# A two-layer graph network: a pair's store and load moved in SP's program, two tiles' variances moved from ACT to DVE

## The chip, the cores and the metric

The kernel runs on one core of a Trainium2 chip. The metric is the device time of one execution in microseconds, as the median of several runs. Five engines take part: TensorE (PE; PEld is its weight load), VectorE (DVE), ScalarE (ACT), GpSimd (POOL) and SyncE (SP, which here only issues transfers).

## What is computed

There are 50,000 nodes and 25,000 edges sorted by target. Two layers run one after the other, each behind a residual and a layer norm. Cut to what matters:

```python
# layer 0: relational messages x[src] * weight, through 8 basis matrices mixed by edge type
agg  = segment_sum(h[src] * norm, etype * N + dst)
x    = layernorm(x + relu(einsum(agg, W_rel) + h_bias + x @ loop_weight))
# layer 1: i = src, j = dst
msg  = x[j] + (edge_attr @ We + be)
h    = (1 + eps) * x + segment_sum(msg, i)
out  = relu(h @ W1 + b1) @ W2 + b2
out  = (out - mean(out)) * rsqrt(var(out) + 1e-5) * gamma + beta    # inner norm
x    = layernorm(x + out)                                          # outer norm
```

## The kernel before, in words

The program is written engine by engine; the order on each engine is the order of its function, and semaphores tie the engines together. Three stages follow each other. `stage1` (basis products of L1282 from 107.5 to 785 us) makes the relational messages, `stage2` (L1382, 801.6 to 1109 us) is the node side of layer 0, and `stage3` (from SP's first L633 at 1116.0 us to the end) is layer 1 with both norms. The change touches `stage3` alone.

`stage3` works in steps. Step i of an engine handles several groups at once, each at its own lag: `node_group(k, u, lag)` names group i - lag, with i = 6k + u. A node group is 4 tiles of 128 nodes, and there are 98 groups; an edge group is 256 edges, again 98. Edges travel in pairs of groups (`m2_pairs`, three slots in the tensor `xg`), since one transfer moves two groups. In loop form six steps make one turn of `Fori`.

An edge group's way, by lag:
- SP loads the pair's rows of `edge_rows` (L633), 72 KB, into the slot.
- PE, lag 2: transposes the attributes (L1416, waits `edges_loaded`), ACT copies (L1588), PE multiplies with `we_sb` (L1459).
- POOL, lag 3: two indirect gathers of x1 rows (L803).
- DVE, lag 4: adds the two (L1186, `m2_summed`).
- SP, lag 5 of the pair's second group: stores the pair into `sum_rows` (L627), 264 KB, `m2_stored`.

The same slot then takes a new pair, so L633 waits in L632 for the pair's own store. A node group's way:
- SP, lag 9: reads four window starts (`window_starts`, a register load, once for two groups), issues four loads of 66 KB from `sum_rows` (L584), then the x1 rows of 256 KB (L458), which wait for `xb3`. In odd steps it first waits for the store of the pair that ends at lag 7.
- DVE, lag 11: one-hot matrix (`make_hot`, L1106). PE, lag 12: sums (L1447, L1449). ACT copies (L1611). PE, lag 13: W1 (L1437). ACT: relu (L1594). PE, lag 14: W2 (L1425, L1428) into `bank[6 + s]`, `o3`.
- Lag 14, inner norm. W2 and b2 are centred beforehand, so a row's variance is its mean square. ACT squares tiles 0 and 1 with an accumulating activation (L1577, `squared3`); DVE takes tiles 2 and 3 by `bn_stats` and `bn_aggr` (L1196, L1207), after it has waited for `squared3`. ACT takes the root of all variances (L1604), DVE the reciprocal (L1223).
- Lag 15, outer norm: DVE scales by gamma (L1177), adds the residual (L1191), `bn_stats` and `bn_aggr` of 4 tiles (L1201, L1212). POOL makes residual plus beta (L813, lag 14).
- ACT, lags 16 and 17: normalises (L1508) and stores `out` (L1566).

SP's step in the source ends with these two conditions: the first guards the store of pair (i-6, i-5), the second the load of pair (i, i+1), both in even steps:

```python
if ok and cu % 2 == 1:
    sp.wait_ge(m2_summed, c + 1)
    ...
if valid(k, u, NG, U) and u % 2 == 0:
    need(sp, m2_stored[u // 2], 16 * k)
```

`reused` gives windows, node rows and one-hot matrices one tensor, which the profile calls marks; `seeds` holds POOL's residual plus beta.

Of the kernel before, what the change touches and what calls it, by code (L numbers as in the profile page):

```python
# [5 lines left out]
def gnn_two_layers(  # L6
# [35 lines left out]
    f32 = mybir.dt.float32  # L42
# [3 lines left out]
    ACT = mybir.ActivationFunctionType  # L46
    AX = mybir.AxisListType

    P = 128
    N, D = x.shape  # L50
# [3 lines left out]
    T = 4  # L54
    GP = T * P
    NG = -(-N // GP)
# [13 lines left out]
    MC = D + 4  # L70
# [3 lines left out]
    ONE = EATTR + ED  # L74
    M2C = D + EC
    LEAD = 2
    SQUARED = 2
    QR = ET // 2
    QC = 2 * P
    QREST = E - (QR - 1) * QC  # L80
# [8 lines left out]
    U = 6  # L89
# [9 lines left out]
    with ctx:  # L99
# [3 lines left out]
        def sem(name):  # L103
            return ctx.enter_context(nc.semaphore(name))
# [121 lines left out]

        lhs_t = sb("lhs_t", [P, 2, GP])
        act_t = sb("act_t", [P, 2, GP])
        squares = srcs[:, 0, :].bitcast(f32).rearrange("p (t d) -> p t d", t=T)
        ea_t = sb("ea_t", [ED + 1, 2, 2 * P])  # L230
        st = sb("st", [P, 2, T, 6])
        st2 = sb("st2", [P, 2, T, 6])
# [140 lines left out]
        sd3 = sem("sd3")  # L373
        rstd3 = sem("rstd3")
        norm3 = sem("norm3")
        squared3 = sem("squared3")
        scaled3 = sem("scaled3")
        y3 = sem("y3")
        st3a = sem("st3a")
# [4 lines left out]
        def need(eng, s, value):  # L384

            if not (isinstance(value, int) and value <= 0):
                eng.wait_ge(s, value)
# [18 lines left out]
        def valid(k, u, count, U=U1):  # L406
            return not isinstance(k, int) or 0 <= U * k + u < count

        def node_group(k, u, lag):


            k, u = back(k, u, lag, U)
            return k, u, U * k + u, valid(k, u, NG, U)
# [39 lines left out]
        def fours_of(rows):  # L453
            return rows.rearrange("(p j) d -> p j d", j=4)
# [28 lines left out]
        def _(sp):  # L483
# [118 lines left out]
            held = [None]  # L602

            def stage3(k, u):
                pk, pu, p, ok = node_group(k, u, 7 + LEAD)
                if ok:
                    if isinstance(p, int) and p == 0:
                        for s in range(2):
                            sp.wait_ge(rows_stored[s], stored2(s))
                        sp.wait_ge(m2_stored[0], 16)  # L610
                    ck, cu, c, ok = node_group(k, u, 7)
                    if ok and cu % 2 == 0:
                        sp.wait_ge(m2_stored[cu // 2], 16 * (ck + 1))
                        sp.sem_inc(wait_passed, 1)
                    need(sp, sum3, p - U + 1)
                    if u % 2 == 0 or isinstance(p, int) and p == 0:
                        held[0] = window_starts(1, p, 1 if u % 2 or last(pk, pu) else 2)
                    load_windows(held[0][-T:] if u % 2 else held[0][0:T], mwin[:, pu, :, :], sum_rows,
                                 windows_loaded[pu])
                    need(sp, xb3, p - U + 1)  # L620
                    sp.sem_inc(wait_passed, 1)
                    load_nodes(sp, pk, pu, x1_rows, nodes_loaded[pu])
                ck, cu, c, ok = node_group(k, u, 5)
                if ok and cu % 2 == 1:
                    sp.wait_ge(m2_summed, c + 1)
                    sp.sem_inc(wait_passed, 1)
                    sp.dma_start(fours_of(sum_rows[bass.ds(COMPACT + (c - 1) * 2 * P, GP), :]),  # L627
                                 m2_pairs[:, cu // 2, :, 0:MC]).then_inc(m2_stored[cu // 2], 16)
                if valid(k, u, NG, U) and u % 2 == 0:
                    c = U * k + u  # L630
                    need(sp, m2_stored[u // 2], 16 * k)
                    sp.sem_inc(wait_passed, 1)  # L632
                    sp.dma_start(m2_pairs[:, u // 2, :, D:M2C], fours_of(edge_rows[bass.ds(c * 2 * P, GP), :]))\  # L633
                        .then_inc(edges_loaded[u // 2], 16)

            each(sp, NG, 2 * U, stage3, U)
            for s in range(2):
# [182 lines left out]
        def _(dve):  # L820
# [347 lines left out]
            def stage3(k, u):  # L1168
                in_k, in_u, inner, inner_ok = node_group(k, u, 14)
                out_k, out_u, outer, outer_ok = node_group(k, u, 15)  # L1170
                m = u % 2
                if outer_ok:

                    dve.wait_ge(rstd3, outer + 1)
                    need(dve, out_done, outer - 1)
                    for j in range(T):
                        ins = dve.scalar_tensor_tensor(out=y[:, out_u % 2, j, :],  # L1177
                                                       in0=bank[6 + out_u % 2][:, j * D:(j + 1) * D],
                                                       scalar=rstd[:, 1 - m, 1, j:j + 1], in1=gamma_sb[:, :],
                                                       op0=ALU.mult, op1=ALU.mult)  # L1180
                    ins.then_inc(scaled3, 1)
                ck, cu, c, ok = node_group(k, u, 4)
                if ok:
                    dve.wait_ge(eam3, c + 1)
                    dve.wait_ge(x1_gathered[cu], 32 * (ck + 1))
                    dve.tensor_tensor(m2(cu)[:, :, 0:D], m2(cu)[:, :, 0:D], m2_banks[cu % 2], ALU.add)\  # L1186
                        .then_inc(m2_summed, 1)
                if outer_ok:
                    dve.wait_ge(scaled3, outer + 1)
                    dve.wait_ge(xb3, outer + 1)  # L1190
                    dve.tensor_tensor(y[:, out_u % 2, :, :], y[:, out_u % 2, :, :], xb[:, out_u % 3, :, :], ALU.add)\  # L1191
                        .then_inc(y3, 1)
                if inner_ok:
                    dve.wait_ge(squared3, inner + 1)
                    for j in range(SQUARED, T):
                        ins = dve.bn_stats(st[:, m, j, :], bank[6 + in_u % 2][:, j * D:(j + 1) * D])  # L1196
                    ins.then_inc(st3a, 1)
                if outer_ok:
                    dve.wait_ge(y3, outer + 1)
                    for j in range(T):  # L1200
                        ins = dve.bn_stats(st2[:, m, j, :], y[:, out_u % 2, j, :])  # L1201
                    ins.then_inc(st3b, 1)
                if inner_ok:
                    dve.wait_ge(st3a, inner + 1)
                    dve.sem_inc(wait_passed, 1)
                    for j in range(SQUARED, T):
                        ins = dve.bn_aggr(mv[:, m, 1, j, :], st[:, m, j, :])  # L1207
                if outer_ok:
                    dve.wait_ge(st3b, outer + 1)
                    dve.sem_inc(wait_passed, 1)  # L1210
                    for j in range(T):
                        ins = dve.bn_aggr(mv[:, m, 0, j, :], st2[:, m, j, :])  # L1212
                if inner_ok or outer_ok:
                    ins.then_inc(mv3, 1)
                pk, pu, p, ok = node_group(k, u, 11)
                if ok:
                    dve.wait_ge(windows_loaded[pu], 64 * groups_of(pu) + 64 * (pk + 1))
                    make_hot(p, pu, sum3, DCOL, mwin, hot3)
                if inner_ok or outer_ok:

                    dve.wait_ge(sd3, inner + 1)
                    need(dve, out_done, inner - 2)
                    dve.reciprocal(rstd[:, m, :, :], sd[:, m, :, :]).then_inc(rstd3, 1)  # L1223
                    dve.wait_ge(rstd3, inner + 1)
                    dve.scalar_tensor_tensor(out=shift[:, m, 0, :].unsqueeze(2), in0=mv[:, m, 0, :, 0:1],  # L1225
                                             scalar=-1.0, in1=rstd[:, m, 0, :].unsqueeze(2),
                                             op0=ALU.mult, op1=ALU.mult).then_inc(norm3, 1)
# [238 lines left out]
        def _(act):  # L1466
# [92 lines left out]
            def stage3(k, u):  # L1559
# [10 lines left out]
                    act.wait_ge(norm3, n + 2)  # L1570
                    normalise(nu, 1 - u % 2, nu % 2, range(HALF), out_half)
                q, inner_ok = node_group(k, u, 14)[2:]
                if inner_ok:

                    act.wait_ge(o3, q + 1)
                    for j in range(SQUARED):
                        ins = act.activation(squares[:, j, :], bank[6 + u % 2][:, j * D:(j + 1) * D], ACT.Square,  # L1577
                                             scale=D ** -0.5, accum_out=mv[:, u % 2, 1, j, 1:2])
                    ins.then_inc(squared3, 1)
                if norms:  # L1580
                    normalise(nu, 1 - u % 2, nu % 2, range(HALF, T), out_done)
                pk, pu, p, ok = node_group(k, u, 2)
# [14 lines left out]
                if inner_ok or outer_ok:  # L1597

                    need(act, rstd3, q - 1)
                    if inner_ok:  # L1600
                        act.wait_ge(squared3, q + 1)
                    act.wait_ge(mv3, q + 1)
                    m = u % 2
                    act.activation(sd[:, m, :, :].unsqueeze(3), mv[:, m, :, :, 1:2], ACT.Sqrt, bias=ln_eps[:, 0:1])\  # L1604
                        .then_inc(sd3, 1)
# [31 lines left out]
```

## Time and profile before

| what | us |
|---|---|
| median of 3 runs | 1756.95 (1754.22 to 1758.13) |
| the profiled execution's own time | 1751.46 |
| its span, first to last instruction | 1749.6 |
| busy in the span: PE | 1487.2 (85%) |
| DVE | 1280.0 (73%) |
| POOL | 966.4 (55%) |
| ACT | 806.1 (46%) |

Busy time counts instructions that compute. An engine's idle time stands beside the event that ended it. SP computes nothing; its rows are the issues of transfers, and what it waits for is listed apart. TensorE's granted clock is given as a share of 2.4 GHz and was 0.888 over the span. Shares over the whole span mix three stages; the rows further down are of the last one unless they say otherwise.

### The profile page before, as it was taken

Reading aid. Unit: us, or ns where it says so; the run is one execution under the profiler, and the core shown is the slowest. Engines: PE = TensorE matmul, PEld = TensorE weight load, DVE = VectorE, ACT = ScalarE, POOL = GpSimd, SP = SyncE. Lnnn points to the kernel's source line nnn. Section 1 sums busy time; section 2 is a strip of 40 time slices with the busy share of each in tenths; the row PEclk is TensorE's granted clock in tenths of the full one; section 3 lists DMA queues with packets and bytes.
Section 4 is the critical chain, followed back from the end, with each engine's and each line's share of the span. In section 5 each row is a group of like instructions: output and inputs, shape, how many; then the busy total and the mean of one; then the engine's idle time right before and its main releaser. Section 6 shows DMA issues by size and latency. Waiting matters only on the chain.

```text
span 1749.6 us, 38362 instructions
## 1 busy us (share of the span) xinstructions
PE 1487.2 (85%) x8088; PEld 1027.8 (59%) x8088; DVE 1280.0 (73%) x5315; ACT 806.1 (46%) x2355; POOL 966.4 (55%) x1257
## 2 busy tenths in 40 slices
PE   0289999999999999996888899678888888888885
PEld 0255555555555555555666666457677676677774
DVE  0746666776666666766999999637787787877888
ACT  0013222233322222334666666426666666666676
POOL 4026555666565565635777677555555565555642
PEclk9969888888888888988999999779899898998998
DMA  5122222233222222316999999456677676766773
GB/s 96 26 58 62 59 63 59 63 68 65 60 59 60 60 64 59 66 43 169 269 267 261 259 264 265 126 149 178 178 182 185 169 190 177 186 182 172 189 192 108
DMA packets 434737, 236.52 MB, mean 135 GB/s; under 512 B 58158, under 2 KB 420687, under 8 KB 434640
## 3 DMA queue, kind: packets, MB, share of 16 engines
q1 hardware_dynamic: 261072, 129.46, 30.9%
q10 hardware_dynamic: 154752, 76.82, 15.1%
q0 software_dynamic: 18816, 29.33, 7.3%
q14 instruction: 82, 0.67, 0.1%
q8 instruction: 15, 0.25, 0.1%
HBM read 154.03 MB, written 81.46 MB: 135 GB/s over the span
## 4 chain that ended last, share of the span: by engine, by line


## 5 line engine op out<-in xcount | busy, mean ns | idle before, releaser
L1282 PE MATMUL bank<-basis_sb,xg_t 128*128 128x512 f32 x784 | 446.3, 721 | 12.0 <-DVE msgs L944 12.0
L1477 ACT ACTIVATE seeds<-bank,coef 128x128 f32<-128x128 f32 x588 | 167.5, 366 | 382.9 <-PE bank L1282 374.4
L944 DVE SCALAR_TENSOR_TENSOR msgs<-bank,coef,msgs 128x128 f32<-128x128 f32 x784 | 216.8, 342 | 86.3 <-PE bank L1282 85.1
L1282 PEld LDWEIGHTS bank<-basis_sb,xg_t 128*128 128x128 f32 x784 | 165.1, 222 | 194.8 <-issue 159.5
L714 POOL TENSOR_TENSOR seed_sum<-seeds 128x128 f32<-128x128 f32 x196 | 124.1, 639 | 270.1 <-ACT seeds L1477 244.6
L1508 ACT ACTIVATE marks<-marks,shift,rstd 128x128 f32<-128x128 f32 x588 | 256.5, 487 | 27.8 <-DVE shift L1225 20.1
L803 POOL DMA_INDIRECT xg<-x_rows,xg x196 | 206.8, 1055 | 108.0 <-DMA xg<-edge_rows 51.3
L783 POOL DMA_INDIRECT edge_rows<-edge_now,place_now x196 | 202.5, 1033 | 91.9 <-issue 46.8
L699 POOL DMA_INDIRECT xg<-in_x,src_now x196 | 189.8, 968 | 86.5 <-issue 45.7
L813 POOL TENSOR_TENSOR seeds<-marks,beta_sb 128x512 f32<-128x512 f32 x98 | 124.5, 1270 | 186.2 <-DVE shift L1225 170.9
L1447 PEld LDWEIGHTS bank<-self_diag,marks 128*128 128x128 f32 x784 | 132.0, 199 | 53.5 <-issue 53.5
L1106 DVE SCALAR_TENSOR_TENSOR marks<-count_up,group_start,marks 128x512 f32<-128x512 f32 x196 | 144.4, 737 | 20.2 <-DMA marks<-msg_rows 12.2
L1447 PE MATMUL bank<-self_diag,marks 128*128 128x128 f32 x784 | 155.6, 281 | 0.0
L1449 PE MATMUL bank<-marks 128*128 128x128 f32 x784 | 154.9, 280 | 0.0
L1382 PE MATMUL bank<-lhs_t,loop_sb 128*128 128x512 f32 x196 | 108.0, 633 | 33.4 <-ACT lhs_t L1531 27.8
L1385 PEld LDWEIGHTS bank<-marks 128*128 128x128 f32 x784 | 103.6, 193 | 47.4 <-issue 47.4
L1196 DVE BATCH_NORM_STATS2 st<-bank 128x6 f32<-128x128 f32 x196 | 48.3, 288 | 106.4 <-ACT srcs L1577 105.5
L1449 PEld LDWEIGHTS bank<-marks 128*128 128x128 f32 x784 | 122.8, 198 | 0.0
L1428 PEld LDWEIGHTS bank<-w_sb,act_t 128*128 128x128 f32 x784 | 118.7, 217 | 5.2
L1416 PE MATMUL bank<-ident,xg 128*33 128x128 f32 x196 | 44.3, 312 | 89.6 <-DMA xg<-edge_rows 58.0
L1428 PE MATMUL bank<-w_sb,act_t 128*128 128x128 f32 x784 | 118.8, 301 | 0.0
L1437 PE MATMUL bank<-lhs_t,w_sb 128*128 128x512 f32 x196 | 113.1, 661 | 4.2 <-ACT lhs_t L1611 4.2
(178 smaller groups left out, 2775.6 us busy)
## 6 DMA issues: line engine op xcount, KB each, us to landing
marks<-msg_rows SPq DMA_DIRECT2D x392, 66.0 KB
marks<-sum_rows SPq DMA_DIRECT2D x392, 66.0 KB
marks<-in_x ACTq DMA_DIRECT2D x97, 256.0 KB
x_rows<-marks ACTq DMA_DIRECT2D x97, 256.0 KB
marks<-x_rows SPq DMA_DIRECT2D x97, 256.0 KB
out<-marks ACTq DMA_DIRECT2D x97, 256.0 KB
msg_rows<-msgs SPq DMA_DIRECT2D x49, 264.0 KB, 3.2
sum_rows<-xg SPq DMA_DIRECT2D x49, 264.0 KB, 4.3
```

The source lines that it names most:

```text
L699: pool.indirect_dma_start(out=xg[:, u, j, :], out_offset=None, in_=x, in_offset=bass.IndirectOffsetOnAxis(ap=src_now[:, u, j:j + 1], axis= ...
L783: pool.indirect_dma_start(out=edge_rows, out_offset=bass.IndirectOffsetOnAxis(ap=place_now[:, s, j:j + 1], axis=0), in_=edge_now[:, s, j, ...
L803: pool.indirect_dma_start(out=m2(cu)[:, j, 0:D], out_offset=None, in_=x1_rows, in_offset=bass.IndirectOffsetOnAxis(ap=m2(cu)[:, j, D + EFR ...
L813: pool.tensor_tensor(xb[:, pu % 3, :, :], xin[:, pu, :, :], beta_sb[:, :].unsqueeze(1).to_broadcast([P, T, D]), ALU.add)\
L944: dve.scalar_tensor_tensor(out=msgs[:, s, j, 0:D], in0=of[:, (b % 4) * D:(b % 4 + 1) * D], scalar=coef[:, s, j, b:b + 1], in1=seed_sum[:, ...
L1106: dve.scalar_tensor_tensor(out=hot[:, u % 3, :, :], in0=count_up[:, :].rearrange("p (t n) -> p t n", n=P), scalar=group_start[:, bass.ds(i ...
L1282: pe.matmul((second_half[w] if half else first_half[j])[:, :], xg_t[:, u % 2, j * P:(j + 1) * P], basis_sb[:, 4 * half:4 * half + 4, :], s ...
L1428: ins = pe.matmul(bank[6 + s][:, j * D:(j + 1) * D], act_t[:, s, j * P:(j + 1) * P], w2_sb[:, :], start=False, stop=(j == T - 1), skip_gro ...
L1447: pe.matmul(b[:, j * P:(j + 1) * P], xin[:, pu, j, :], self_diag[:, :], start=True, stop=False, skip_group_check=True)
L1449: ins = pe.matmul(b[:, j * P:(j + 1) * P], mwin[:, pu, j, 0:D], hot[:, pu % 3, j, :], start=False, stop=True, skip_group_check=True)
L1477: ins = act.activation(seeds[:, j, b, :], first_half[j][:, b * D:(b + 1) * D], ACT.Copy, scale=coef[:, u % 2, j, b:b + 1])
L1508: ins = act.activation(res[:, u % 2, j, :], y[:, ys, j, :], ACT.Identity, scale=rstd[:, m, 0, j:j + 1], bias=shift[:, m, 0, j:j + 1])
```

## The change

In SP's `stage3` the store and the load of a pair stand ahead of the node group's loads instead of behind them. The store stays in even steps, now as the first thing. The load moves from even steps to odd ones: step i loads pair (i-1, i), first in the step, and its wait for the slot's earlier store (`m2_stored`) moves with it. On DVE, `bn_stats` and `bn_aggr` of the inner norm run over all four tiles and wait for `o3` instead of `squared3`. ACT's two squares with their waits and the semaphore go.

```diff
--- before.py
+++ after.py
@@ -74,7 +74,6 @@
     ONE = EATTR + ED
     M2C = D + EC
     LEAD = 2
-    SQUARED = 2
     QR = ET // 2
     QC = 2 * P
     QREST = E - (QR - 1) * QC
@@ -226,7 +225,6 @@
 
         lhs_t = sb("lhs_t", [P, 2, GP])
         act_t = sb("act_t", [P, 2, GP])
-        squares = srcs[:, 0, :].bitcast(f32).rearrange("p (t d) -> p t d", t=T)
         ea_t = sb("ea_t", [ED + 1, 2, 2 * P])
         st = sb("st", [P, 2, T, 6])
         st2 = sb("st2", [P, 2, T, 6])
@@ -373,7 +371,6 @@
         sd3 = sem("sd3")
         rstd3 = sem("rstd3")
         norm3 = sem("norm3")
-        squared3 = sem("squared3")
         scaled3 = sem("scaled3")
         y3 = sem("y3")
         st3a = sem("st3a")
@@ -602,6 +599,18 @@
             held = [None]
 
             def stage3(k, u):
+                ck, cu, c, ok = node_group(k, u, 5)
+                if ok and cu % 2 == 1:
+                    sp.wait_ge(m2_summed, c + 1)
+                    sp.sem_inc(wait_passed, 1)
+                    sp.dma_start(fours_of(sum_rows[bass.ds(COMPACT + (c - 1) * 2 * P, GP), :]),
+                                 m2_pairs[:, cu // 2, :, 0:MC]).then_inc(m2_stored[cu // 2], 16)
+                ck, cu, c, ok = node_group(k, u, 1)
+                if ok and cu % 2 == 0:
+                    need(sp, m2_stored[cu // 2], 16 * ck)
+                    sp.sem_inc(wait_passed, 1)
+                    sp.dma_start(m2_pairs[:, cu // 2, :, D:M2C], fours_of(edge_rows[bass.ds(c * 2 * P, GP), :]))\
+                        .then_inc(edges_loaded[cu // 2], 16)
                 pk, pu, p, ok = node_group(k, u, 7 + LEAD)
                 if ok:
                     if isinstance(p, int) and p == 0:
@@ -620,18 +629,6 @@
                     need(sp, xb3, p - U + 1)
                     sp.sem_inc(wait_passed, 1)
                     load_nodes(sp, pk, pu, x1_rows, nodes_loaded[pu])
-                ck, cu, c, ok = node_group(k, u, 5)
-                if ok and cu % 2 == 1:
-                    sp.wait_ge(m2_summed, c + 1)
-                    sp.sem_inc(wait_passed, 1)
-                    sp.dma_start(fours_of(sum_rows[bass.ds(COMPACT + (c - 1) * 2 * P, GP), :]),
-                                 m2_pairs[:, cu // 2, :, 0:MC]).then_inc(m2_stored[cu // 2], 16)
-                if valid(k, u, NG, U) and u % 2 == 0:
-                    c = U * k + u
-                    need(sp, m2_stored[u // 2], 16 * k)
-                    sp.sem_inc(wait_passed, 1)
-                    sp.dma_start(m2_pairs[:, u // 2, :, D:M2C], fours_of(edge_rows[bass.ds(c * 2 * P, GP), :]))\
-                        .then_inc(edges_loaded[u // 2], 16)
 
             each(sp, NG, 2 * U, stage3, U)
             for s in range(2):
@@ -1191,8 +1188,8 @@
                     dve.tensor_tensor(y[:, out_u % 2, :, :], y[:, out_u % 2, :, :], xb[:, out_u % 3, :, :], ALU.add)\
                         .then_inc(y3, 1)
                 if inner_ok:
-                    dve.wait_ge(squared3, inner + 1)
-                    for j in range(SQUARED, T):
+                    dve.wait_ge(o3, inner + 1)
+                    for j in range(T):
                         ins = dve.bn_stats(st[:, m, j, :], bank[6 + in_u % 2][:, j * D:(j + 1) * D])
                     ins.then_inc(st3a, 1)
                 if outer_ok:
@@ -1203,7 +1200,7 @@
                 if inner_ok:
                     dve.wait_ge(st3a, inner + 1)
                     dve.sem_inc(wait_passed, 1)
-                    for j in range(SQUARED, T):
+                    for j in range(T):
                         ins = dve.bn_aggr(mv[:, m, 1, j, :], st[:, m, j, :])
                 if outer_ok:
                     dve.wait_ge(st3b, outer + 1)
@@ -1570,13 +1567,6 @@
                     act.wait_ge(norm3, n + 2)
                     normalise(nu, 1 - u % 2, nu % 2, range(HALF), out_half)
                 q, inner_ok = node_group(k, u, 14)[2:]
-                if inner_ok:
-
-                    act.wait_ge(o3, q + 1)
-                    for j in range(SQUARED):
-                        ins = act.activation(squares[:, j, :], bank[6 + u % 2][:, j * D:(j + 1) * D], ACT.Square,
-                                             scale=D ** -0.5, accum_out=mv[:, u % 2, 1, j, 1:2])
-                    ins.then_inc(squared3, 1)
                 if norms:
                     normalise(nu, 1 - u % 2, nu % 2, range(HALF, T), out_done)
                 pk, pu, p, ok = node_group(k, u, 2)
@@ -1597,8 +1587,6 @@
                 if inner_ok or outer_ok:
 
                     need(act, rstd3, q - 1)
-                    if inner_ok:
-                        act.wait_ge(squared3, q + 1)
                     act.wait_ge(mv3, q + 1)
                     m = u % 2
                     act.activation(sd[:, m, :, :].unsqueeze(3), mv[:, m, :, :, 1:2], ACT.Sqrt, bias=ln_eps[:, 0:1])\
```

SP before, at the end of an even step and the start of the odd one behind it (L458 is the x1 load, L627 the store, L633 the edge load, L584 the windows):

```order
L458 ISA [waits xb3]
L458 DMA marks<-x_rows 128x4x128
L625 ISA
L627 ISA [waits m2_summed]
L627 DMA sum_rows<-xg 512x1x132
L387 REGISTER_ALU
L633 ISA [waits m2_stored0]
L633 DMA xg<-edge_rows 128x4x36
L387 REGISTER_ALU [waits m2_stored0]
L584 ISA [waits sum3]
L584 DMA marks<-sum_rows 128x132
```

SP in the changed kernel, the start of the same even step (L606 is the store, L572 the window starts, L581 the windows):

```order
L606 ISA [waits m2_summed]
L606 DMA sum_rows<-xg 512x1x132
L384 ISA
L572 ISA [waits sum3]
L572 TENSOR_LOAD win_row
L581 ISA
L581 DMA marks<-sum_rows 128x132
```

and its end with the start of the odd step (L455 is the x1 load, L612 the edge load):

```order
L581 DMA marks<-sum_rows 128x132
L455 ISA [waits xb3]
L455 DMA marks<-x_rows 128x4x128
L384 REGISTER_ALU
L612 ISA [waits m2_stored0]
L612 DMA xg<-edge_rows 128x4x36
L384 REGISTER_ALU [waits m2_stored0]
L581 ISA [waits sum3]
L581 DMA marks<-sum_rows 128x132
```

Between the store and the wait for its landing there now stand the window starts, four window loads and the x1 load; the load of the pair keeps its neighbours, the even step's x1 load and the odd step's windows, except that the store is no longer between.

DVE before, inside one step of `stage3`:

```order
L1191 TENSOR_TENSOR marks<-marks,seeds 128x512 [waits xb3,scaled3]
L1196 BN_STATS st<-bank 128x6 [waits squared3]
L1196 BN_STATS st<-bank 128x6
L1201 BN_STATS st<-marks 128x6 [waits y3]
L1201 BN_STATS st<-marks 128x6 x3
L1207 BN_AGGR mv<-st 128x2 [waits st3a]
L1207 BN_AGGR mv<-st 128x2
```

and in the changed kernel:

```order
L1188 TENSOR_TENSOR marks<-marks,seeds 128x512 [waits xb3,scaled3]
L1193 BN_STATS st<-bank 128x6 [waits o3]
L1193 BN_STATS st<-bank 128x6 x3
L1198 BN_STATS st<-marks 128x6 [waits y3]
L1198 BN_STATS st<-marks 128x6 x3
L1204 BN_AGGR mv<-st 128x2 [waits st3a]
L1204 BN_AGGR mv<-st 128x2 x3
```

Two BN_STATS and two BN_AGGR come to each step, and the wait is for PE's `o3`; nothing else moves on DVE.

## Rows read from the trace of the kernel before

**Rows 1.** Windows: us, each engine's busy us (instructions), clock, DMA share, GB/s
```profile
1180.00:1700.00 520.00, 444.83 (x2847) 367.65 (x2845) 412.37 (x1819) 338.11 (x1034) 288.19 (x254) 0.92 0.69 181
...
800.00:1110.00 310.00, 278.01 (x1746) 211.72 (x1747) 294.68 (x1329) 207.47 (x476) 220.33 (x288) 0.99 0.96 254
```

**Rows 2.** Waits of SP's queue in 1180 to 1700: total us, times, longest
```profile
SPq L632 <- DMA sum_rows<-xg: 154.5, 41, 5.0
```

**Rows 3.** Waits of all engines in 1180 to 1700
```profile
DVE st L1196 <- ACT srcs L1577: 94.9, 43, 4.8
...
PE bank L1416 <- DMA xg<-edge_rows: 51.4, 25, 3.8
```

**Rows 4.** Timeline of SP, 1400 to 1426: start, us, line, operation
```profile
1402.22 0.61 SPq L627 DMA_DIRECT2D sum_rows<-xg  x1
1406.98 0.59 SPq L633 DMA_DIRECT2D xg<-edge_rows  x1
1407.91 1.90 SPq L584 DMA_DIRECT2D marks<-sum_rows  x4
1410.09 0.38 SPq L458 DMA_DIRECT2D marks<-x_rows  x1
1411.79 1.89 SPq L584 DMA_DIRECT2D marks<-sum_rows  x4
...
1414.73 0.62 SPq L627 DMA_DIRECT2D sum_rows<-xg  x1
```

**Rows 5.** Line 627, the store, in 1180 to 1750: issue to landing
```profile
DMA to landing us min/median/max: 3.7/4.4/5.3
```

**Rows 6.** Timeline of PE, 1250 to 1270
```profile
1251.17 0.41 PE L1416 MATMUL bank<-ident,xg 128*33 128x128 f32 x2
...
1255.90 0.41 PE L1416 MATMUL bank<-ident,xg 128*33 128x128 f32 x2
...
1257.26 1.02 PE L1437 MATMUL bank<-lhs_t,w_sb 128*128 128x512 f32 x2
...
1264.14 0.38 PE L1416 MATMUL bank<-ident,xg 128*33 128x128 f32 x2 [3.44 <-DMA xg<-edge_rows]
...
1265.63 1.92 PE L1437 MATMUL bank<-lhs_t,w_sb 128*128 128x512 f32 x2
```

**Rows 7.** Line 1191, once in each output step
```profile
L1191 DVE TENSOR_TENSOR marks<-marks,seeds x98: 681/685/1191, 1172.9 to 1742.3; 128x512 f32<-128x512 f32 x98
```

**Rows 8.** Timeline of DVE, 1686 to 1690
```profile
1687.21 0.68 DVE L1191 TENSOR_TENSOR marks<-marks,seeds 128x512 f32<-128x512 f32 x1
```

**Rows 9.** Timeline of DVE, 1399 to 1410
```profile
1399.75 0.69 DVE L1191 TENSOR_TENSOR marks<-marks,seeds 128x512 f32<-128x512 f32 x1
1400.39 0.50 DVE L1196 BATCH_NORM_STATS2 st<-bank 128x6 f32<-128x128 f32 x2
1400.80 0.86 DVE L1201 BATCH_NORM_STATS2 st<-marks 128x6 f32<-128x128 f32 x4
...
1401.81 0.38 DVE L1212 BATCH_NORM_AGGREGATE mv<-st 128x2 f32<-128x6 f32 x4
1402.12 0.75 DVE L1106 SCALAR_TENSOR_TENSOR marks<-count_up,group_start,marks 128x512 f32<-128x512 f32 x1
...
1404.49 0.69 DVE L1191 TENSOR_TENSOR marks<-marks,seeds 128x512 f32<-128x512 f32 x1
...
1408.56 1.12 DVE L1177 SCALAR_TENSOR_TENSOR marks<-bank,rstd,gamma_sb 128x128 f32<-128x128 f32 x4 [0.47 <-issue]
```

**Rows 10.** Timeline of all engines, 1710 to 1722
```profile
1714.04 1.27 POOL L813 TENSOR_TENSOR seeds<-marks,beta_sb 128x512 f32<-128x512 f32 x1 [3.33 <-DVE shift L1225]
...
1714.99 0.86 DVE L1191 TENSOR_TENSOR marks<-marks,seeds 128x512 f32<-128x512 f32 x1
```

**Rows 11.** Timelines of SP and PE at the start of the last stage
```profile
1163.71 0.57 SPq L633 DMA_DIRECT2D xg<-edge_rows  x1
...
1166.28 0.53 PE L1416 MATMUL bank<-ident,xg 128*33 128x128 f32 x2 [2.84 <-issue]
```

## The prediction

> **What bounds the kernel now.** The change lies in the last stage alone, so I read that stage and not the whole span. First its windows [rows 1]: in 520 us PE is busy 444.83 us and DVE 412.37 us, so neither is full, and the DMA engines are at 0.69 of their time. Something makes both engines wait. The pace comes from line 1191, which runs once in each output step: 98 times from 1172.9 to 1742.3 us [rows 7], the 86th at 1687.21 [rows 8]. The first 85 steps take 514.3 us, 6.05 each; the last 12, which have no edge work beside them, take 55.1 us, 4.59 each.
>
> Then the waits. SP's queue waits 154.5 us, 41 times, for one thing: the pair's store has to land before its slot is loaded again [rows 2]. PE waits for exactly that load (51.4 us in 25 cases), and DVE for ACT's squares (94.9 us in 43), which themselves come late because PE does [rows 3].
>
> SP's timeline shows why [rows 4]. The store is issued at 1402.22, the load behind it at 1406.98, after the landing; then come four windows, the x1 load, again four windows and the x1 load, and the next store at 1414.73. SP has no free time in those 12.5 us: apart from the store's landing it waits for nothing that shows. Two steps of 6.05 are 12.1 us, so the pair on SP is the bound, with 3.8 us a pair of pure waiting (154.5 over 41). PE pays twice: in full steps its L1416 comes every 4.73 us, then it stands for 3.44 us, and right after that stall L1437 takes 1.92 us instead of 1.02 [rows 6], which is the 1.2 GHz level of its clock in place of 2.4. The stage's mean grant is 0.92 [rows 1].
>
> **What the change does, step by step.**
>
> *The store goes ahead of the windows.* Between the odd step's x1 load (issued 1410.09, 0.38 long) and the next store at 1414.73 lie 4.26 us: window starts, four windows, x1 load [rows 4]. They now stand between the store and its landing. The store lands 3.7 to 5.3 us after its issue, median 4.4 [rows 5]; its issue of 0.61 and the 4.26 make 4.9, so the landing is nearly always covered. What is left of the pair is load, four windows, x1 load: 1406.98 to 1410.47, 3.5 us. SP's pair becomes 4.9 + 3.5 = 8.4 us. The load keeps its place in SP's row, so being "an odd step later" costs nothing by itself.
>
> *The new wait.* The store now stands first, before `m2_summed`, with the windows queued behind it. The sum it waits for is DVE's L1186 of the step before. SP needs 8.4 us of a pair that will last 10.9 (below), so it can lose 2.5 us here and still keep pace, and windows are issued two steps before L1106 needs them. I cost it at nothing; the cover is those two steps.
>
> *PE.* Without stalls it needs 4.73 us a step [rows 6] and, kept busy, should stay at 2.4 GHz.
>
> *DVE gets more work and becomes the bound.* A full step from L1191 to L1191 is 1399.75 to 1404.49, 4.74 us without idle [rows 9]. Two `bn_stats` took 0.41 us from start to start (1400.39 to 1400.80), four `bn_aggr` 0.31 (1401.81 to 1402.12) [rows 9]. Two more of each are 0.41 + 0.155 = 0.56 us. By twice the length of the single rows it would be more: 0.50 for two `bn_stats` and 0.19 for half of 0.38 make 0.69. What is DVE's step before the addition? Below by 4.74. Above by (520 - 94.9) us over the 86 steps of that window (520 / 6.05), 4.94. The difference is mostly the loop's turn once in six steps, where L1177 stands 0.47 us for nothing [rows 9], 0.08 a step. I take the middle of the bounds, 4.88. The new step is 4.88 + 0.56 = **5.44 us**, with ends 4.74 + 0.56 = 5.30 and 4.94 + 0.69 = 5.63.
>
> *ACT loses its two squares.* It had idle time in every step (338.11 of 520 us busy [rows 1]) and stays far from the bound: nothing. That DVE waits for PE instead of ACT helps only where it waited, and it no longer will.
>
> *The sum.* 85 steps at 5.44 are 462.4 us, 12 at 4.59 + 0.56 = 5.15 are 61.8, together 524.2 instead of 569.4: **-45.2**. The start: PE's step behind which the first outputs come waited until 1166.28 for the load issued at 1163.71 [rows 11], and two store landings of about 3.8 us before it are now covered, at most 7.6 us; PE's own steps there take part of it, so I take **-6**, between 0 and -7.6. The end of the program stays. The profiled execution goes from 1751.5 to about 1700; the median of the runs shown lies 5.5 us above that execution, so I forecast **1706** for the median. The ends of DVE's step move it by 97 x -0.14 = -14 and 97 x +0.19 = +18.
>
> *A rule beside it.* In the tail, POOL's L813 runs 1714.04 to 1715.31 and DVE's L1191, started 1714.99, takes 0.86 us [rows 10], against 0.69 in a full step [rows 9]. Trainium skill, "SBUF — State Buffer", the part on who interferes with whom: a DVE instruction with two SBUF inputs and a GpSimd instruction that reads SBUF use one shared port, and the later blocks. The tail's row agrees in sign. It speaks against this change only if L813 moves onto L1191, which is rival B.
>
> **Rivals.**
>
> *B. DVE is paced as forecast but collides.* Once POOL no longer waits for late loads, L813 falls elsewhere in DVE's step. If it meets L1191 each time, 0.86 - 0.69 = 0.17 us a step: 97 x 0.17 = +16, so 1722. If also one pair in three keeps a stall of 1.7 us (half of the 3.44 in [rows 6]; 14 of them, +24), 1746. For: in the tail the collision is there. Against: L813 starts when DVE's step ends, and in full steps L1191 keeps its 0.69 us.
>
> *C. The transfers are the bound.* The stage moves 181 GB/s at a share of 0.69. At 5.44 instead of 6.05 us a step that would be 0.77. If 181 were all that so many small rows allow, nothing is won: 1757. Against: stage 2, with rows of the same kind, holds 0.96 and 254 GB/s [rows 1].
>
> *D. Slower: the round trip grows.* The store stands behind an odd step's windows and x1 load in SP's queue, and all transfers come denser. SP's pair is the landing plus 3.5 us. It bounds the stage again from a landing of 10.9 - 3.5 = 7.4 us, and the kernel is slower than before from 12.1 - 3.5 = 8.6. At 9.0 the pair is 12.5 us, 6.25 a step, 85 x 0.20 = +17, and the 12 tail steps add 6.7: about 1780. Against: the store was behind the same transfers before, and no landing was over 5.3 [rows 5].
>
> *E. Faster than forecast.* If only the two `bn_aggr` show (0.155) and the `bn_stats` fill small gaps, the step is 4.9 to 5.0 and the time some 45 us less, 1661. DVE's full steps show no such gaps, so this is remote.
>
> *F. The change does not do what it says*: the order of instructions shows the store moved past one step's loads, so the wait is covered unless the store's own wait for `m2_summed` takes its place. That could be if DVE finished L1186 over 2.5 us later than SP arrives. It would give back part of the gain only, as in B.
>
> **How the numbers follow.** Forecast (1688 to 1724, DVE bound, its own ends) 0.74; B and F, 1722 to 1750, 0.13; C 0.04; D 0.05; E 0.04. The predicted time is that of the first, 1706. The range 1688 to 1730 holds the forecast and the better half of B, some 0.8 after a discount for terms I may have missed. Below 0.2% (3.5 us) this kernel's measurement cannot tell a difference: faster 0.91 (forecast, B, F and E), same 0.04 (C), slower 0.05 (D).
>
> **What would show it.** In the changed profile: SP's wait for the store nearly gone, store to load still some 5 us with windows between; PE's waits for the edge load gone and its clock at 1.0 in the stage; L1191's successor in steps of 5.3 to 5.6 us; DVE over 90% busy with no wait for `o3`; its `bn_stats` group four to a step. It would be wrong if the pair's period on SP stayed near 12 us, if the store's landing passed 7 us, or if DVE idled for windows, gathers or PE.

## The result, and the profile after

| | before | changed |
|---|---|---|
| median | 1757.54 us (4 runs, 1754.22 to 1758.40) | 1684.51 us (4 runs, 1678.93 to 1694.56) |
| profiled execution | 1751.46 | 1685.68 |
| its span | 1749.6 | 1683.8 |
| L1191, now L1188: first and last | 1172.9, 1742.3 | 1171.6, 1676.5 |

The ratio is 0.9594, 95% interval 0.9547 to 0.9642: 4.1% faster. The forecast was 1706 us with a range from 1688 to 1730, so the direction and the bound came as forecast and the gain was larger than the range allowed. A few executions in this study, of the kernel before too, were 20 to 40 us shorter than the others of their kernel at a higher mean clock, so medians are compared below. In the profile the difference lies in the last stage. Line 1188 of the changed kernel is L1191 of before [rows 7]:

```profile
L1188 DVE TENSOR_TENSOR marks<-marks,seeds x98: 683/687/1212, 1171.6 to 1676.5; 128x512 f32<-128x512 f32 x98
```

Its 97 steps take 504.9 us, 5.205 each, where they took 569.4 us, 5.870 each; the forecast was 524.2 us, 5.404 each.

SP's timeline in the changed kernel (answers to [rows 4]; L606 store, L581 windows, L455 x1 load, L612 edge load):

```profile
1402.45 0.62 SPq L606 DMA_DIRECT2D sum_rows<-xg  x1
1404.21 1.91 SPq L581 DMA_DIRECT2D marks<-sum_rows  x4
1406.39 0.39 SPq L455 DMA_DIRECT2D marks<-x_rows  x1
1407.15 0.60 SPq L612 DMA_DIRECT2D xg<-edge_rows  x1
1408.11 1.89 SPq L581 DMA_DIRECT2D marks<-sum_rows  x4
1410.28 0.38 SPq L455 DMA_DIRECT2D marks<-x_rows  x1
1413.45 0.63 SPq L606 DMA_DIRECT2D sum_rows<-xg  x1
```

The load follows the store after 4.7 us, as before, but windows and x1 load now stand in between. The queue's free time has moved to the other end: 2.8 us between the end of the odd step's x1 load (1410.66) and the next store. Without it the pair of 11.0 us shown here has 8.2 us of work for SP, where 8.4 were forecast. Its waits in 1180 to 1640 (answers to [rows 2]):

```profile
SPq L605 <- DVE xg L1183: 84.6, 43, 3.5
SPq L630 <- POOL seeds L810: 2.7, 2, 1.6
SPq L611 <- DMA sum_rows<-xg: 1.2, 4, 0.3
```

The landing costs 1.2 us in these 460 us, where it cost 154.5 in 520. What SP waits for now is DVE, 2.0 us a pair. The windows of that stretch (answers to [rows 1]; us, busy us of PE, PEld, DVE, ACT, POOL, clock, DMA share, GB/s):

```profile
1180.00:1640.00 460.00, 433.45 (x2887) 353.42 (x2885) 449.17 (x2198) 287.00 (x701) 292.53 (x254) 1.00 0.81 209
```

DVE is busy 98% of the time, and PE's granted clock is 1.00 where it was 0.92. PE's longest wait in the stretch is 1.4 us; it was 3.8 [rows 3]. DVE's own waits in the stretch:

```profile
DVE marks L1174 <- issue: 5.4, 12, 0.5
DVE marks L1103 <- issue: 0.5, 2, 0.4
```

It waits for no other engine and no transfer. The 0.45 us come every 31.5 us, once in six steps, as the loop's turn does. One of its straight steps (answers to [rows 9]; L1193 and L1204 are the inner norm's statistics):

```profile
1423.41 0.70 DVE L1188 TENSOR_TENSOR marks<-marks,seeds 128x512 f32<-128x512 f32 x1
1424.03 0.88 DVE L1193 BATCH_NORM_STATS2 st<-bank 128x6 f32<-128x128 f32 x4
1424.83 0.85 DVE L1198 BATCH_NORM_STATS2 st<-marks 128x6 f32<-128x128 f32 x4
1425.60 0.36 DVE L1204 BATCH_NORM_AGGREGATE mv<-st 128x2 f32<-128x6 f32 x4
1425.88 0.34 DVE L1209 BATCH_NORM_AGGREGATE mv<-st 128x2 f32<-128x6 f32 x4
1426.14 0.75 DVE L1103 SCALAR_TENSOR_TENSOR marks<-count_up,group_start,marks 128x512 f32<-128x512 f32 x1
...
1428.49 0.70 DVE L1188 TENSOR_TENSOR marks<-marks,seeds 128x512 f32<-128x512 f32 x1
```

5.08 us, against 4.74 before. The four `bn_stats` take 0.80 us from start to start, where two took 0.41: +0.39. But from L1198 to L1103 it is 1.31 us (1424.83 to 1426.14), and in [rows 9] the same way, L1201 to L1106 with two aggregates fewer, was 1.32 (1400.80 to 1402.12). The four new instructions cost 0.34 us here instead of the 0.56 that I had reckoned, and the aggregates seem to cost nothing. Single steps differ by a few hundredths, so the experiments take the miss apart by means over many steps.

### The profile page after: what moved, and what is told of

The parts are those of the page before. It is cut to its first block, busy times and chain, and to the rows that moved or that the text cites. A ratio compares the mean times of both kernels' runs of the same rounds, so it can differ in the third digit from the quotient of the medians.

```text
span 1683.8 us, 38347 instructions
## 1 busy us (share of the span) xinstructions
PE 1473.9 (88%) x8088; PEld 1010.7 (60%) x8088; DVE 1315.2 (78%) x5707; ACT 744.0 (44%) x1963; POOL 968.0 (57%) x1257
## 4 chain that ended last, share of the span: by engine, by line
## 5 line engine op out<-in xcount | busy, mean ns | idle before, releaser
L1505 ACT ACTIVATE marks<-marks,shift,rstd 128x128 f32<-128x128 f32 x588 | 247.0, 484 | 31.1 <-DVE shift L1222 26.8
L800 POOL DMA_INDIRECT xg<-x_rows,xg x196 | 210.3, 1073 | 65.8 <-issue 50.8
L810 POOL TENSOR_TENSOR seeds<-marks,beta_sb 128x512 f32<-128x512 f32 x98 | 124.5, 1270 | 156.7 <-DVE shift L1222 147.5
L1103 DVE SCALAR_TENSOR_TENSOR marks<-count_up,group_start,marks 128x512 f32<-128x512 f32 x196 | 144.2, 736 | 18.4 <-DMA marks<-msg_rows 12.6
L1444 PEld LDWEIGHTS bank<-self_diag,marks 128*128 128x128 f32 x784 | 128.2, 194 | 47.0 <-issue 47.0
L1446 PE MATMUL bank<-marks 128*128 128x128 f32 x784 | 153.0, 277 | 0.0
L1434 PE MATMUL bank<-lhs_t,w_sb 128*128 128x512 f32 x196 | 108.2, 634 | 32.3 <-ACT lhs_t L1599 28.9
L1174 DVE SCALAR_TENSOR_TENSOR marks<-bank,rstd,gamma_sb 128x128 f32<-128x128 f32 x392 | 110.4, 345 | 5.9 <-issue 5.7
L1425 PEld LDWEIGHTS bank<-w_sb,act_t 128*128 128x128 f32 x784 | 103.1, 192 | 3.8
L1528 ACT ACTIVATE lhs_t<-bank 128x512 f32<-128x512 f32 x98 | 58.5, 597 | 103.7 <-PE bank L1382 43.0
L1382 PE MATMUL bank<-marks 128*128 128x128 f32 x784 | 104.2, 276 | 0.0
```

Of the source, the lines that this page charges most:

```text
L800: pool.indirect_dma_start(out=m2(cu)[:, j, 0:D], out_offset=None, in_=x1_rows, in_offset=bass.IndirectOffsetOnAxis(ap=m2(cu)[:, j, D + EFR ...
L810: pool.tensor_tensor(xb[:, pu % 3, :, :], xin[:, pu, :, :], beta_sb[:, :].unsqueeze(1).to_broadcast([P, T, D]), ALU.add)\
L1103: dve.scalar_tensor_tensor(out=hot[:, u % 3, :, :], in0=count_up[:, :].rearrange("p (t n) -> p t n", n=P), scalar=group_start[:, bass.ds(i ...
L1382: ins = pe.matmul(bank[2 + s][:, j * P:(j + 1) * P], mwin[:, pu, j, 0:D], hot[:, pu % 3, j, :], start=False, stop=(j == T - 1), skip_group ...
L1444: pe.matmul(b[:, j * P:(j + 1) * P], xin[:, pu, j, :], self_diag[:, :], start=True, stop=False, skip_group_check=True)
L1446: ins = pe.matmul(b[:, j * P:(j + 1) * P], mwin[:, pu, j, 0:D], hot[:, pu % 3, j, :], start=False, stop=True, skip_group_check=True)
```

## The experiments

Each kernel ran beside the kernel before on one chip. Time before the last stage varies by execution: the first load of a pair was issued between 1104.1 and 1130.3 us in the traces of this study, though no edit touches what is ahead of it. So the steps of the last stage, first to last L1191 over 97, are the sharper measure, and the table at the end gives them.

**SP's order alone.** Kernel of before with the new head of SP's `stage3`; ACT keeps its squares:

```diff
             def stage3(k, u):
+                ck, cu, c, ok = node_group(k, u, 5)
+                if ok and cu % 2 == 1:
+                    sp.wait_ge(m2_summed, c + 1)
...
+                ck, cu, c, ok = node_group(k, u, 1)
+                if ok and cu % 2 == 0:
+                    need(sp, m2_stored[cu // 2], 16 * ck)
...
                 pk, pu, p, ok = node_group(k, u, 7 + LEAD)
```

> Only SP's order is changed; ACT keeps its two squares, DVE its two bn_stats. Theory (SP's round trip was the bound, the statistics are a cost): a step of DVE is then 4.88 us, PE's 4.73, so 85 steps fall from 6.05 to about 4.9 us, -98 us, and 1655 us for the median, some 30 us under the changed kernel. Rival (DVE's wait for ACT's squares is itself part of the bound, and going round ACT is half of the gain): steps stay at 5.3 us or more, DVE waits for the squares, and the time is 1690 us or more.

Median 1642.59 us beside 1746.89: 0.940 of it, and 4.822 us a step. The theory holds and the rival falls; in 1180 to 1600 us DVE never waits for the squares, and SP waits 51.8 us for DVE and for no landing. PE and DVE are both nearly full there, 415.22 and 408.35 of 420 us busy.

```profile
L1191 DVE TENSOR_TENSOR marks<-marks,seeds x98: 683/690/1207, 1174.1 to 1641.8; 128x512 f32<-128x512 f32 x98
```

One half of the change is faster than the whole, by 0.383 us a step, 37 us. The means of the full steps that start in 1180 to 1600 us (86 here, 80 in the changed kernel) say where it lies, from the start of each group to the start of the next: the inner `bn_stats` take 0.406 us and in the changed kernel 0.799; the inner `bn_aggr` 0.251 and 0.279; the outer `bn_aggr` behind them 0.352 and 0.332. So the added `bn_stats` are +0.39 and the added `bn_aggr`, both places together, +0.01.

**The statistics alone.** The changed kernel with SP's order of before:

```diff
-                    dve.wait_ge(squared3, inner + 1)
-                    for j in range(SQUARED, T):
+                    dve.wait_ge(o3, inner + 1)
+                    for j in range(T):
...
-                    for j in range(SQUARED, T):
+                    for j in range(T):
```

(and ACT's squares gone, as in the change).

> Only the statistics are changed; SP keeps the order of before. Theory: SP's pair of 12.1 us stays the bound, DVE's longer step (5.25 us) fits into 6.05, so the time is that of before, 1757 us within 6. Rival (DVE's extra work lies on the path in the steps that follow a stall): 85 x 0.37 = +31 us, 1788 us. Rival of the other sign (the path over ACT was part of the bound): 1730 us or less.

1750.78 us, ratio 1.0010, interval 0.9971 to 1.0049: no difference. Its steps are 5.801 us, and SP still waits for its landing (in 1180 to 1600 us):

```profile
SPq L630 <- DMA sum_rows<-xg: 119.8, 35, 4.4
```

While SP is the bound DVE's extra work lies in its idle time. It costs only once that bound is gone, so the price of the statistics can't be read from the kernel before.

**The load alone.** The load goes to the end of the odd step; the store stays last in the even one:

```diff
-                if valid(k, u, NG, U) and u % 2 == 0:
-                    c = U * k + u
-                    need(sp, m2_stored[u // 2], 16 * k)
+                ck, cu, c, ok = node_group(k, u, 1)
+                if ok and cu % 2 == 0:
+                    need(sp, m2_stored[cu // 2], 16 * ck)
```

> Kernel of before with only the pair's load moved to the odd step, behind that step's windows and x1 load; the store stays last in the even step. Theory (what counts is what stands between the store and the first wait for its landing): the odd step's windows now wait for the landing in place of the load, nothing is covered, 1757 us within 8, and SP's wait shows at L614 instead of L632. Rival (the load's place was what mattered): it falls as in the changed kernel, under 1700 us.

1741.88 us, ratio 0.9973, interval 0.9942 to 1.0004. The wait has only changed its line, to L614, which guards the odd step's windows. In an odd step i it is for the store of pair (i-7, i-6), the one issued in the step just before, and not for an older one (again in 1180 to 1600 us):

```profile
SPq L614 <- DMA sum_rows<-xg: 119.9, 36, 4.3
```

Its trace has shorter steps than that of the kernel before (5.678 us), but that one is from another chip; side by side the two differ by 5 us, with an interval from -1 to 10 us. So the odd step as the load's place gives little; most of the gain comes from the store standing ahead of its own step's windows.

**The store between windows and x1 load.** The changed kernel with a smaller cover:

```diff
+                    store_pair()
                     need(sp, xb3, p - U + 1)
                     sp.sem_inc(wait_passed, 1)
                     load_nodes(sp, pk, pu, x1_rows, nodes_loaded[pu])
+                else:
+                    store_pair()
```

(`store_pair` holds the block that the change puts first).

> The changed kernel with the pair's store issued between an even step's windows and its x1 load, so that only the x1 load covers the landing. Theory (SP's pair is landing plus what is not under it): landing 3.9 + load, windows, x1 load of the odd step 3.5 + window starts and windows of the even step 3.6 = 11.0 us, 5.5 a step against DVE's 5.23, so 85 x 0.27 = +23 us over the changed kernel, about 1707 us. SP waits for the landing again (about 3 us a pair). Rival (the store's mere earlier place is enough, DVE stays the bound): within 4 us of the changed kernel, 1684.

1711.80 us, 5.480 us a step; ratio to before 0.9829, interval 0.9772 to 0.9887. SP's timeline in this kernel (L607 store, L613 edge load):

```profile
1407.36 0.62 SPq L607 DMA_DIRECT2D sum_rows<-xg  x1
1408.26 0.39 SPq L455 DMA_DIRECT2D marks<-x_rows  x1
1411.25 0.59 SPq L613 DMA_DIRECT2D xg<-edge_rows  x1
...
1418.36 0.62 SPq L607 DMA_DIRECT2D sum_rows<-xg  x1
```

A pair is 11.0 us as worked out, 2.6 of them waiting (92.9 us in 36 cases in 1180 to 1600 us), PE stalls again, up to 2.5 us for the edge load, and its granted clock is 0.96. So the sum for SP's pair, landing plus what is not under it, was right at the one point where it was forecast and could be measured; in the changed kernel it only has to lie below DVE's pace.

**What the four instructions cost.** Two of the inner aggregates left out of the changed kernel (the variance of tiles 0 and 1 is then not computed):

```diff
-                    for j in range(T):
+                    for j in range(2, T):
                         ins = dve.bn_aggr(mv[:, m, 1, j, :], st[:, m, j, :])
```

> The changed kernel with four inner bn_stats but bn_aggr for tiles 2 and 3 only, so that the inner variance of tiles 0 and 1 is left out. It prices the part of my added 0.56 us a step that I missed. Theory (the two bn_aggr run inside a gap that the wait between the two groups leaves anyway): L1204 to L1209 falls from 0.28 to 0.24 us and no more, the time by 0 to 4 us. Rival (each bn_aggr costs its 0.078 us): -0.155 us a step, -15 us.

5.190 us a step against 5.205: 0.015 us for two aggregates, where I had set 0.155. A second trace of the changed kernel has 5.210 (table below), so the step is good to some 0.005 us. The rival falls. DVE in this kernel:

```profile
1429.14 0.23 DVE L1204 BATCH_NORM_AGGREGATE mv<-st 128x2 f32<-128x6 f32 x2
1429.37 0.38 DVE L1209 BATCH_NORM_AGGREGATE mv<-st 128x2 f32<-128x6 f32 x4
1429.76 0.75 DVE L1103 SCALAR_TENSOR_TENSOR marks<-count_up,group_start,marks 128x512 f32<-128x512 f32 x1
```

Two take 0.23 us from start to start and four take 0.28. Part of that comes back behind them: from L1209 to L1103 it is 0.39 us here and 0.26 in the step of the changed kernel shown above, 0.353 and 0.332 in the mean. Then four more than the change has:

```diff
+                    for j in range(T):
+                        dve.bn_aggr(mv_more[:, m, j, :], st[:, m, j, :])
                     for j in range(T):
                         ins = dve.bn_aggr(mv[:, m, 1, j, :], st[:, m, j, :])
```

> The changed kernel with four more bn_aggr of the inner norm into a tile that nobody reads. Four against two cost 0.012 us a step. Theory (what ends the gap between these and L1103 is DVE's own instruction issue, a fixed length that four fill): further ones cost their 0.07 to 0.08 us each, +0.28 us a step, 97 x 0.28 = +27 us, about 1711 us. Rival (bn_aggr is nearly free for DVE at any number): under +5 us.

1699.02 us and 5.388 us a step: 0.183 us for four, 0.046 each, between theory and rival. So `bn_aggr` isn't free in itself; the two of the change fall into time that passes with or without them. The groups now follow each other in 0.26 to 0.28 us (L1205 at 1425.60, L1207 at 1425.88, L1212 at 1426.14, L1104 at 1426.41):

```profile
1425.60 0.36 DVE L1205 BATCH_NORM_AGGREGATE mv_more<-st 128x2 f32<-128x6 f32 x4
1425.88 0.34 DVE L1207 BATCH_NORM_AGGREGATE mv<-st 128x2 f32<-128x6 f32 x4
1426.14 0.34 DVE L1212 BATCH_NORM_AGGREGATE mv<-st 128x2 f32<-128x6 f32 x4
1426.41 0.71 DVE L1104 SCALAR_TENSOR_TENSOR marks<-count_up,group_start,marks 128x512 f32<-128x512 f32 x1
```

That DVE's instruction issue is what holds L1103 back, as I wrote, is argued and not shown.

**One tile, and three, squared on ACT**, with SP's new order:

```diff
-    SQUARED = 2
+    SQUARED = 1
```

> New order on SP, ACT squares one tile, DVE takes three. Theory (DVE is the bound, a bn_stats costs it 0.2 us, a bn_aggr nothing): step 4.854 + 0.19 = 5.05 us, 97 x 0.19 = +18 us over the order alone, about 1661 us. Rival (the cost is one for leaving ACT altogether, not per tile): 1643 or 1680 us, but not the middle.

1666.48 us and 4.996 us a step, +0.174 over two squares; the next tile, to the changed kernel, is +0.209. The cost goes by the tile, and roughly evenly.

```diff
-    SQUARED = 2
+    SQUARED = 3
```

> New order on SP, ACT squares three tiles, DVE takes one. Theory: DVE's step falls under PE's 4.73 us and PE becomes the bound, so the step goes from 4.854 to 4.75 to 4.80 us, -5 to -10 us against the order alone, about 1635 us. Rival (ACT's third square of 0.47 us delays the squares that DVE waits for, or the root): DVE waits for the squares and the time is 1650 us or more.

1639.09 us, ratio 0.9413, interval 0.9349 to 0.9476, and 4.705 us a step. PE is busy 99.7% of the stretch (418.86 of 420 us), at full clock:

```profile
1180.00:1600.00 420.00, 418.86 (x2920) 351.19 (x2918) 396.56 (x1686) 361.46 (x1239) 297.53 (x258) 1.00 0.89 232
```

DVE's waits for ACT's squares come to 4.3 us in all. PE is the bound here, and its transfers run at 232 GB/s, so the 181 of before was no ceiling.

**The three again on one chip**, five rounds each:

> The changed kernel again, beside the next two on one chip. Its steps were 5.232 us; the ratio to before should lie at 0.959, and the stage's start (first load of a pair to first L1188) at 48 to 51 us as in the five other kernels with the store ahead of the windows, not at the 54.3 of its one trace.

> SP's order alone, again with two squares on ACT. Steps of 4.85 us; 97 x 0.378 = 37 us under the changed kernel of this same chip, ratio to before 0.939. If the step is right and the time is not, the difference lies before the last stage.

> SP's order with three squares on ACT. Steps of 4.74 us, PE without idle; 97 x 0.11 = 11 us under the order alone, ratio to before 0.933. Rival: within 0.2% of the order alone.

Medians: 1684.34, 1649.08 and 1638.74 us beside 1745.83, so 0.965, 0.945 and 0.939, each 0.006 above what I expected. The changed kernel took the 1684 us of the first chip again, the kernel before 12 us less than there; why is open, and it makes the change 3.5% here against 4.1% in the result. The distances between the three are 35 and 10 us, as expected from the steps (37 and 11). The stage's start, from the first load of a pair to the first L1188, is 51.3 us in the changed kernel, just outside 48 to 51.

| kernel | first L1191 | last | us a step |
|---|---|---|---|
| before | 1172.9 | 1742.3 | 5.870 |
| changed | 1171.6 | 1676.5 | 5.205 |
| order alone | 1174.1 | 1641.8 | 4.822 |
| statistics alone | 1177.6 | 1740.3 | 5.801 |
| load alone | 1183.3 | 1734.1 | 5.678 |
| two aggregates less | 1154.7 | 1658.1 | 5.190 |
| store in the middle | 1174.7 | 1706.3 | 5.480 |
| one square, new order | 1170.8 | 1655.4 | 4.996 |
| three squares, new order | 1179.9 | 1636.3 | 4.705 |
| four aggregates more | 1163.7 | 1686.4 | 5.388 |
| changed, again | 1172.3 | 1677.7 | 5.210 |
| order alone, again | 1165.3 | 1633.5 | 4.827 |
| three squares, again | 1173.0 | 1629.3 | 4.704 |

## Why the prediction was off, step by step

**SP is the bound in the kernel before: right.** The store in the middle, the load alone and the order alone show it from three sides.

**The landing is covered: right.** 1.2 us of waits are left of 154.5. The landing was a little shorter too, 3.9 us at the median against 4.4 [rows 5]. The cause of that wasn't tried.

**The new wait costs nothing: right.** SP waits for `m2_summed` 2.0 us a pair, near the 2.5 us of slack, and DVE's L1103 waits for windows at no time.

**PE at full clock: right**, 1.00. After a stall L1437 had taken 1.92 us instead of 1.02 [rows 6]; in the changed kernel no wait of PE for an edge load is left. Trainium skill, "TensorE: Matmul & The Clock Gate", Part 1: the array runs at half its clock by default, and activity releases it. By that rule removing the stalls gives back the slow stretches too, and the trace agrees, 0.92 to 1.00.

**DVE becomes the bound: right, but its step was mis-sized.** This is the step that failed. I wrote 4.88 + 0.56 = 5.44 us for the stretch with edge work; those steps took 5.232, and the mean over all 97 came out at 5.205 instead of 5.404. The base was good: the order alone, which has DVE's old work without stalls, gives 4.822, and my terms without the 0.56 give (85 x 4.88 + 12 x 4.59) / 97 = 4.844. (The 4.88 isn't the middle of 4.74 and 4.94, which is 4.84; it is the middle once the 0.08 of the loop's turn is added to the lower one. The order alone had 4.854 in its first 85 steps.) The addition was 0.383 us instead of 0.56. Of the difference of 0.177, 0.155 - 0.015 = 0.140 lies in the two aggregates; of the other 0.037, 0.02 is that two `bn_stats` cost 0.39 and not 0.41, and the rest was not traced. I had taken half of a group of four, 0.31 / 2, as if each cost its share of the way to the next instruction. But the trace of before had a group of two beside it, in the step of [rows 9]:

```profile
1401.57 0.23 DVE L1207 BATCH_NORM_AGGREGATE mv<-st 128x2 f32<-128x6 f32 x2
```

It stands 0.24 us to the next group at 1401.81, only 0.07 less than the four take, so the price was overstated by what the rows already showed. My lower end carried the same 0.56, so the range had a false floor: 5.30 us a step was its best case for the 85 steps, and 5.232 lies below it. In time: 97 x 0.199 = 19.3 us.

**The start: -6 forecast, -2.6 in this trace.** First L633 (1116.0 us) to first L1191 was 56.9 us; first L612 to first L1188 is 54.3, by this row and the one on L1188 above:

```profile
L612 SPq DMA_DIRECT2D xg<-edge_rows x49: 540/591/661, 1117.3 to 1595.3; - x49
```

In the second trace of the changed kernel it was 51.3, with the order alone 48.1: the forecast's size was fair, and this one execution gained less.

**The median.** I took the median 5.5 us above the profiled execution, as before the change; it came out 1.2 below. The steps' 19.3 less 3.4 of the start and 1.3 by which the stage began later make 14.6, the distance from the forecast 1700.5 to the profiled 1685.7 but for rounding; the other 6.7 of the 21.5 us lie here.

**The rivals.** B fell, but not because the two stay apart. L1188 has a median of 687 ns, and yet POOL's L810 is still running when it starts in 66 of the 80 full steps that start in 1180 to 1600 us. What counts is for how long. A full step and one of the tail:

```profile
1427.36 1.27 POOL L810 TENSOR_TENSOR seeds<-marks,beta_sb 128x512 f32<-128x512 f32 x1 [1.17 <-DVE shift L1222]
1428.49 0.70 DVE L1188 TENSOR_TENSOR marks<-marks,seeds 128x512 f32<-128x512 f32 x1
...
1635.65 1.27 POOL L810 TENSOR_TENSOR seeds<-marks,beta_sb 128x512 f32<-128x512 f32 x1 [3.74 <-DVE shift L1222]
1636.59 0.88 DVE L1188 TENSOR_TENSOR marks<-marks,seeds 128x512 f32<-128x512 f32 x1
```

Up to 0.15 us of overlap leave L1188 at 0.68 to 0.70 us (53 steps); 0.22 to 0.23 us, in 13 steps, make it 0.76 to 0.78; 0.31 us, in the tail, make it 0.86 to 0.88. The kernel before has the same pattern, 0.75 to 0.76 us in 11 steps, so the change added nothing here. By the page "SBUF — State Buffer" of the Trainium skill (who interferes with whom) the later of the two is blocked until the first is done. The trace agrees in that L1188 grows with the overlap, by some 0.13 us less than the overlap itself; spans on POOL are rough, so the 0.13 is too.

C fell: 209 GB/s, and 232 with three squares. D fell: no landing over 4.5 us. E named the right outcome, a cheaper addition, by the wrong instruction: I let the `bn_stats` fall into gaps and the aggregates show, and it is the other way round. (By E's own terms its step was 4.88 + 0.155 = 5.04 and its gain 40 us, not 4.9 to 5.0 and 45.) F fell: single waits for `m2_summed` reach 3.5 us, but DVE waits for no window behind them.

## What to carry to other kernels

In this kernel a queue that issued a store, waited for it and reused its buffer lost nearly the whole round trip, 3.8 us a pair. Where that is so, put the work that the queue has to issue anyway between the two, and size the cover against the landing: here 0.6 us for the store's own issue and 3.7 us of issues behind it covered a landing of 3.9 us, while 0.7 us behind it left 2.6 us of waiting. A change with two parts has to be costed in the kernel that the other part leaves: here the statistics on DVE cost nothing before the reorder and 37 us after it, so taking only the reorder, or three squares on ACT with it, gives 0.94 of before instead of 0.96. When instructions are added to an engine that will be the bound, take the difference of start-to-start times of two group sizes, and let the lower end of the range be zero for those that may fall into time that passes anyway.

## What the runs showed that I had not expected

Two `bn_aggr` of 128x6 beside two others cost DVE 0.015 us a step, four more 0.183. Two more `bn_stats` cost 0.39 us from start to start, close to the 0.41 of the sum, so the surprise lies in the aggregates. POOL's L810 still running beside DVE's L1188 cost it nothing for up to 0.15 us, and nearly 0.2 us of DVE's time for 0.31. And the last stage's start varied from 1104.1 to 1130.3 us between executions whose program is the same up to there; what sets it was not tried.
